# Experts of a language-model tower on TensorE: single steps against double steps

**Profile.** One profiled execution on the slowest core, in us unless ns is written; L12 is line 12 of the kernel. 1 busy time (PEld: TensorE's weight loads), 2 busy tenths in 40 slices (PEclk: granted clock), 3 DMA queues, 4 the chain that ended last, 5 costly groups with the idle time before them and its releaser, 6 DMA issues.

```text
span 593.9 us, 8251 instructions
## 1 busy us (share of the span) xinstructions
PE 534.8 (90%) x2798; PEld 279.4 (47%) x2798; DVE 413.9 (70%) x1114; ACT 381.5 (64%) x619; POOL 16.9 (3%) x29
## 2 busy tenths in 40 slices
PE   1898899999999997779999999999847999999995
PEld 1555685334333333656666676666524333333331
DVE  6887797566627555898999999999876336334343
ACT  0379746655666653448888887888734656765653
POOL 4060000000000000000000000000000000000000
PEclk9989998999999998979999999999988999999998
DMA  7910010422131313000000000000000312222220
GB/s 202 252 26 1 6 49 1 128 53 72 37 93 43 95 59 106 1 1 1 1 1 1 1 2 1 1 1 1 1 1 4 108 54 72 76 81 81 69 89 18
DMA packets 26840, 28.08 MB, mean 47 GB/s; under 512 B 12240, under 2 KB 17392, under 8 KB 26736
## 3 DMA queue, kind: packets, MB, share of 16 engines
q1 hardware_dynamic: 24496, 26.98, 16.1%
q10 hardware_dynamic: 2304, 0.58, 0.6%
HBM read 26.24 MB, written 1.31 MB: 46 GB/s over the span
## 4 chain that ended last, share of the span: by engine, by line
PE 51%; DVE 32%; issue 6%; ACT 6%; DMA 3%; SPq 1%; DVEq 0%; ACTq 0%
PE bank L1509 21%; PE bank L1520 20%; DVE l1mom L1240 3%; DVE Xs L1233 3%; DMA Ph<-in_itok 2%; PE bank L1355 2%; DVE Xn L1265 2%; DVE small L1201 2%; DVE Cen L1246 2%; DVE Mm L1226 1%; DVE ksm L1170 1%; DVE Ph L1195 1%; DVE small L1189 1%; ACT Hd L735 1%; PE bank L1422 1%
## 5 line engine op out<-in xcount | busy, mean ns | idle before, releaser
L647 ACT ACTIVATE Hd<-bank,b1all 128x512 f32<-128x512 f32 x256 | 154.9, 688 | 89.0 <-PE bank L1509 88.9
L1520 PE MATMUL bank<-Hd,w2m 128*64 128x512 f32 x512 | 123.7, 605 | 0.9 <-DVE Rest L1084 0.9
L1084 DVE SCALAR_TENSOR_TENSOR Tmp<-bank,b2col,Wb 128x512 f32<-128x512 f32 x56 | 42.0, 750 | 105.7 <-PE bank L1520 104.8
L1520 PEld LDWEIGHTS bank<-Hd,w2m 128*64 128x64 f32 x512 | 31.2, 136 | 85.9 <-issue 80.3
L1509 PE MATMUL bank<-Ph,w1m 64*128 64x512 f32 x256 | 65.2, 628 | 1.3 <-DVE Sc L1015 1.3
L1509 PE MATMUL bank<-XT,w1m 64*128 64x512 f32 x256 | 65.3, 625 | 0.0
L735 ACT ACTIVATE Hd<-bank,lvecs 128x512 f32<-128x512 f32 x64 | 38.7, 688 | 3.3 <-PE bank L1678 3.1
L1509 PEld LDWEIGHTS bank<-XT,w1m 64*128 64x128 f32 x256 | 23.0, 190 | 37.5 <-issue 18.9
L1629 PE MATMUL bank<-bd,XT 128*128 128x128 f32 x256 | 35.9, 285 | 5.2 <-ACT Hd L735 5.1
L1629 PEld LDWEIGHTS bank<-bd,XT 128*128 128x128 f32 x256 | 32.0, 196 | 17.8 <-ACT Hd L735 16.8
L1088 DVE TENSOR_TENSOR Rest<-Rest,Tmp 128x512 f32<-128x512 f32 x56 | 38.7, 692 | 1.9
(11 more groups left out here) (212 smaller groups left out, 825.6 us busy)
## 6 DMA issues: line engine op xcount, KB each, us to landing
Wb<-gate_rows SPq DMA_DIRECT2D x128, 128.0 KB, 2.9
Ph<-in_x SPq DMA_DIRECT2D x4, 512.0 KB, 9.3
Ph<-in_itok SPq DMA_DIRECT2D x4, 384.0 KB, 10.0
w1m<-in_w1e SPq DMA_DIRECT2D x1, 1028.0 KB, 19.2
w2m<-in_w2e SPq DMA_DIRECT2D x2, 512.0 KB, 13.7
w1m<-in_w1e SPq DMA_DIRECT2D x1, 1024.0 KB, 5.5
out<-Hs SPq DMA_DIRECT2D x16, 64.0 KB, 2.1
Hd<-in_w1all SPq DMA_DIRECT2D x1, 512.0 KB, 15.0
```

The lines of the kernel that those rows point to most:

```text
L647: ac.activation(Hd[:, st.ring, k // 2, k % 2, :], bank[k][:, :], func, bias=b1all[:, st.m, st.e, k // 2:k // 2 + 1]).then_inc(up_read, 1)
L1084: ve.scalar_tensor_tensor(dst, bank[st.down_bank][:, :], b2, Wb[:, st.t % RING, :], ALU.add, ALU.mult).then_inc(down_read, 1)
L1520: ins = te.matmul(bank[st.down_bank][h * D:(h + 1) * D, :], w2m[:, st.e, hc * D:(hc + 1) * D], Hd[:, st.ring, hc, h, :], start=(hc == 0), ...
```

**Timings so far.**

| | us |
|---|---|
| median of 3 runs | 600.17 (596.51 to 604.88) |
| span of the profiled execution | 593.9 |
| first mixture, first up to last down | 92.5 to 229.5 |
| the four layers | 229.5 to 458.6 |
| second mixture, first up to last down | 458.6 to 587.2 |

**Reference program.**

```
hidden[e] = act(x @ W1[e] + b1[e])          # 64 -> 256; gelu in the first mixture, relu in the second
y        += gate[e] * (hidden[e] @ W2[e] + b2[e])   # 256 -> 64
```

**Patch.** It touches the two mixtures and nothing else.

- PE's order: before the down of an even n come two ups, `ahead(m, n)`: U1 U2 D0 D1 U3 U4 D2 D3 ... U29 U30 D28 D29 U31 D30 D31. The side work stays behind the down of its n, so at an even n it lies between the two downs. ct of the first mixture moves from n = 14 to 13, that of the second from 12 to 11.
- PSUM: the ups and the side work take banks in turn from six, 0 1 2 3 6 7 (`plan.next`); the downs keep 4 and 5. Each use waits for the reading of the use before it in its bank.
- The gelu rows have three buffers, n % 3; the third lies in `onehot`, which is dead by then.
- On ACT `weights_out(0, 0)`, `xt_out`, `turned_out`, `tanh_gap` and so on move by one step so that they fit the order. On DVE `mixed` moves from n = 10, 18, 26 to 9, 17, 25; the norms and the routing stay at their n (2 x `layernorm` at n = 5 and 18, `routed` 10, `route_weights` 12).

```diff
+    def next(self, key):
+        self.add(key, UP_BANKS[self.turn % len(UP_BANKS)])
+        self.turn += 1
...
+UP_BANKS = (0, 1, 2, 3, 6, 7)
+
+BESIDE = (
+    {0: (("ct", 0, 0), ("ct", 0, 1)), 2: (("xt", 1, 2), ("xt", 1, 3)), 4: (("o0", 2), ("o0", 3)),
+     8: (("xm", 0, 2), ("xm", 0, 3)), 9: (("at", 0, 0),), 10: (("gate", 0, 1),), 11: (("xe", 0, 2), ("xe", 0, 3)),
+     13: (("ct", 0, 2), ("ct", 0, 3)), 17: (("at", 0, 1),), 25: (("at", 0, 2),)},
+    {1: (("xm", 1, 2), ("xm", 1, 3)), 4: (("gate", 1, 1),), 9: (("at", 1, 0),), 11: (("ct", 1, 2), ("ct", 1, 3)),
+     17: (("at", 1, 1),), 25: (("at", 1, 2),)},
+)
...
-        self.ring = n % 2
-        self.down_bank = 5 - self.ring
+        self.ring = n % 3
+        self.down_bank = 5 - n % 2
...
         def bank_free(key):
-            b, n = use[key]
-            if n:
-                nc.tensor.wait_ge(psum_free[b], n)
-            return bank[b]
+            old = plan.before[key]
+            if old is not None:
+                if old[0] == "up":
+                    _, m, n, k = old
+                    nc.tensor.wait_ge(up_read, 4 * (STEPS * m + n) + k + 1)
+                else:
+                    taken(nc.tensor, old)
+            return bank[use[key][0]]
...
+        def hidden_rows(st):
+            if st.ring == 2:
+                return onehot[:, :, :, :].rearrange("p a b c -> p (a b c)").bitcast(F32)[:, 0:4 * GC].rearrange(
+                    "p (c h t) -> p c h t", c=2, h=2)
+            return Hd[:, st.ring, :, :, :]
...
                 if n == 0:
                     retrieved(3)
                     tanh_gap(0, 0)
-                if n == 1:
+                if n == 2:
                     weights_out(0, 0)
-                if n == 3:
+                if n == 4:
                     xt_out(1, 2)
                     xt_out(1, 3)
-                if n == 9:
+                if n == 10:
                     turned_out(0, 2)
                     turned_out(0, 3)
                 if n == 12:
                     operand_out(2)
                     operand_out(3)
-                if n == 13:
                     tanh_gap(0, 1)
-                if n == 15:
+                if n == 14:
                     weights_out(0, 1)
...
+                if n == 9:
+                    mixed(0, 0)
                 if n == 10:
-                    mixed(0, 0)
                     routed(0, 1)
...
+                if n == 17:
+                    mixed(0, 1)
                 if n == 18:
-                    mixed(0, 1)
                     mixed_in(0, 0)
                     layernorm(4, 0, Hs, Xs)
...
                 for k in range(4):
                     hs = slice(k % 2 * D, (k % 2 + 1) * D)
-                    if not st.very_first:
-
-                        pe.wait_ge(up_read, 4 * st.t + k - 3)
-                    te.matmul(bank[k][:, :], w1m[hs, st.e, k // 2 * P:(k // 2 + 1) * P],
+                    dst = bank_free(("up", st.m, st.n, k))
+                    te.matmul(dst[:, :], w1m[hs, st.e, k // 2 * P:(k // 2 + 1) * P],
...
             def experts_in(m):
 
-                for b in range(6):
-                    pe.wait_ge(psum_free[b], use["before experts", m][b])
...
+            def ahead(m, n):
+
+                if n % 2 == 0:
+                    up(Step(m, n + 1))
+                    if n + 2 < STEPS:
+                        if n + 2 in (8, 16, 24):
+                            operand_in(m, (n + 2) // E)
+                        up(Step(m, n + 2))
+
             for n in range(STEPS):
-                if n + 1 < STEPS:
-                    if n + 1 in (8, 16, 24):
-                        operand_in(0, (n + 1) // E)
-                    up(Step(0, n + 1))
+                ahead(0, n)
                 down(Step(0, n))
...
-                if n == 14:
+                if n == 13:
                     turn_weights(0, 1)
```

**Forecast.** TensorE was taken to bound the mixtures. From a span of 593.9 us, savings of 9.4 and 0.6 and costs of 0.3, 1.0 and 1.3 gave 586.5; with 6.3 added, 592.8, predicted as 593 us, range 588 to 601.

**Outcome.** The kernel now needs 1.4% less time.

The changed kernel takes 590.57 us in the median of 4 runs (588.52 to 593.48), before 600.57 us (596.51 to 604.88): a ratio of 0.9861, 95% interval 0.9814 to 0.9908. Measured again beside 12 runs of before it takes 592.49 us (7 runs, 588.89 to 593.77) against 596.56, ratio 0.9911 (0.9877 to 0.9945). So it is 0.9% to 1.4% faster. The span of the profiled run is 586.8 us where before has 593.9; I had worked out 586.5.

What follows compares the result with a forecast made beforehand.

Steps and rivals of the forecast that it cites:

- The saving per seam: In both mixtures, two ups together save 0.20 us and two downs together 0.15 us; 9.4 us in all.
- Rival 1: In both mixtures only the ends of a form are saved, 5.0 in place of 9.4: 597.2 us; chance 0.20.
- rival 3: In the mixtures the 0.35 us belongs to each half step, whatever stands before it: 602.2 us; chance 0.13.
- The two waits: In the first mixture TensorE waits 1.0 us for the gates before ct, and 1.3 us before D21.
- Rival 2: In the first mixture both added waits don't appear, and bank ties cost nothing: 590.2 us; chance 0.13.
- The ties: Second ups behind a `turn_back` result need its bank just as VectorE has read it; 0.3 us for five places.
- A late tanh: In the first mixture `tanh_gap(0, 1)` makes gelu 13 late by under 1 us, covered before D13, so costs nothing.
- the slower rival: ScalarE paces the second up of each pair, about 1.0 us for each of 30 pairs: 623 us; chance 0.04.
- The start of the first mixture: The gates' chain moves back by 1.72 us, D2 to 111.98; the gain of 0.20 was already counted.
- The start of the second: With six banks U1 of the second mixture waits for none; at most 1.0 us less, 0.6 taken.
- The sum: Whole span: 593.9 less 9.4 and 0.6, plus 0.3, 1.0 and 1.3, gives 586.5 us.
- From span to time: The median of the runs lies 6.3 us above the whole kernel's span, so the time is 592.8 us.

Runs made afterwards that it cites:

- norm_odd: The changed kernel with the norm of the first half, layernorm(4, 0), at n = 19 instead of n = 18; one run took 589.47 us.
- both mended versions: all_mended and sum_early: the changed kernel with the norm, ct and the tanh of the routing moved later; 586.63 and 584.92 us.
- four_banks: The changed kernel with the ups on four banks (0 to 3) and the side work on 6 and 7; 620.64 us, ratio 1.0371.
- two_rows: The changed kernel with two buffers for the gelu rows in place of three; one run of 588.3 us.
- all_mended: The changed kernel with norm at n = 19, ct at n = 14, tanh behind step 13, lone side key's bank one place later; 586.63 us, ratio 0.9821.
- sum_early: The changed kernel with norm, ct and tanh moved later, and VectorE reading a lone side bank between the weighing's multiply and add; 584.92 us, ratio 0.9793.
- again: The changed kernel once more, unaltered, against before; 592.49 us, ratio 0.9911.

**Why the prediction was right, and where it wasn't.**

**The saving per seam: right.** 0.21 us for ups and 0.16 for downs, against 0.20 and 0.15. Rival 1, that only the ends are saved, falls with the loads at 0.43 us across the seam; rival 3, that each half step costs it anyway, with the pairs at 3.63 and 3.58, and with the step back at 3.78 when the single order runs on the same banks.

**The two waits: right in place, a little small.** 1.10 us before ct (1.0 forecast), 1.23 before D21 (1.3). Counted by what the rows of TensorE lose against a pair of 3.58 it is 1.18 and 1.46 (155.01 to 159.77; 186.77 to 191.81). The second loses more because it also breaks a pair of downs and takes its seam; `norm_odd` gave back 1.46. Rival 2 falls.

**The ties: mis-sized.** I gave 0.3 us (0 to 1) for a bank that VectorE has read at 2.42 us when TensorE is due at 2.41. The rows gave 0.16, 0.17 and 0.17 us behind the finished groups of the first mixture, 0.25, 0.16 and 0.16 in the second and 0.36 behind the router's scores there: 1.43 us. In the five places with 0.16 or 0.17 VectorE's read ends within 0.01 us of when TensorE is due, as I had worked out, and the pair still lost 0.16. In the other two it ends 0.09 and 0.20 us after that (501.42 for 501.33; 486.15 for 485.95) and the pair lost 0.25 and 0.36: the lateness and another 0.16. I had counted five places; there are seven.

**A late tanh: wrong.** "`tanh_gap(0, 1)` stands before gelu 13 on ScalarE and makes it late by under 1 us; D13, behind U14 and D12 (3.5 us), covers it." Gelu 13 started 1.50 us after U13's start and not 1.16:

```profile
152.65 2.41 ACT L683 ACTIVATE Hd<-bank,b1all 128x512 f32<-128x512 f32 x4
```

I looked for who needs the gelu's rows, but the second up of the same pair needs its banks, with the 0.31 us to spare that I had worked out two paragraphs before, and 0.34 was gone. It cost 0.23 us (3.86 against 3.63) and was gone in both mended versions. That is the slower rival at one place of 30; at all of them, with four banks, it costs what `four_banks` shows.

**The start of the first mixture: a term left out.** I named the waits of `experts_in` in the change and gave them no price. They held U0 for 0.7 to 0.9 us. In the two traces U1 came 1.49 us earlier, at 97.31 where before has it at 98.80, as U0 took 0.47 less too. That part is not the change's: the same kernel run again has U0 at 3.72 us, longer than before, at a lower granted clock. D2 came at 110.41 (before 110.26) with U4 done already. I had 111.98 without that gain, and 111.98 - 1.49 = 110.49.

**The start of the second: 0.4 of 0.6.** From U0 to U3 it is 11.56 us (456.10 to 467.66) where before has 12.31 (458.61 to 470.92); 0.75 less, of which two seams hold 0.37. The size is uncertain. The same stretch takes 10.45 us in `norm_odd`, where the granted clock is 1.00 throughout it; in before and after it is 0.50 for two of the first microseconds.

**The sum: right, but so close in part by luck, through errors of opposite sign.** 9.4 + 0.6 - 2.6 = 7.4 forecast, 7.1 in the spans. Left out on the one side is the start of the first mixture, on the other the ties and the tanh (1.66 instead of 0.3). One of my signs was itself wrong: the first mixture was to be "4 to 5 us shorter", but my own terms give it 4.3 of seams less 2.3 of waits, so 2; it was 1.53 without what lies before U0. The second was to be about 5 shorter and was 4.61.

**From span to time: wrong.** I set 6.3 us between a span and the median of the runs. The runs of after give 588.52 for a span of 586.8, so 1.7 lies around a span, and the rest of the 6.3 was that the profiled run of before was a quick one among its fellows. It did not matter for a difference.

**The order doesn't need the third buffer**, as `two_rows` shows.

The Trainium skill (TensorEngine Tiling (Array Packing), Key Properties) has the drain at a change of tiling mode, and the cost of 0.35 us for a change there and back fits. The same skill (TensorE: Matmul & The Clock Gate) lets weight loads be pulled ahead of running matmuls, and the loads at 0.43 us over the seams of after agree. That this stops at a wait not yet satisfied would explain the rows of this case, where D31's first loads of the earlier trace rows and the second ups behind a lone key were late; no run here tests it by itself.

**What to carry to other kernels.**

Where two forms of matmul alternate and each change shows one or two tenths of a microsecond between weight loads, group the steps by form; count how many side steps split the groups, for each takes its share of the saving back. Before that, put the reads of each bank beside the time at which its next writer is due: a margin of 0.3 us was enough here, one of 0 was not (and one of 0.05, in `all_mended`, by the plan, was not either), and any side copy on the reading engine has to be charged against that margin, not only against who needs its output. When the writer's order is changed, the readers' orders have to be moved with it: copies that came a step late cost 5.6 us of the first mixture (142.71 against 137.15).

**What the runs showed of the hardware.**

A wait that is satisfied just as its matmul is due is not free: the pair of ups loses 0.16 us, most of what its seam is worth (0.21). It loses the lateness on top when the bank comes 0.09 or 0.20 us late, and nothing when the bank was read 0.72 us before it was due (`sum_early`).

The runs of one kernel spread from 588.5 to 593.8 us. Between the two that are profiled the difference of 5.2 us in the spans lies mainly (4.3) in the layers, and the clock differs where these end. The same code, after and `again`, in 440 to 456 us (engines' busy time and counts, then the granted clock in the column behind POOL):

```profile
440.00:456.00 16.00, 11.24 (x60) 7.92 (x60) 8.94 (x26) 7.04 (x11) 0.00 (x0) 0.82 0.00 1
```

```profile
440.00:456.00 16.00, 12.47 (x46) 8.73 (x48) 7.71 (x24) 5.86 (x9) 0.00 (x0) 0.51 0.00 0
```

At 0.51 TensorE is at the lower of its two levels, 1.2 GHz, nearly all of that time, and at 0.82 it is at the higher one, 2.4 GHz, for the larger part. Why it falls there in one run and not in another stays open. `norm_odd` shows the same in its layers (233.10 us, with the first mixture 2.03 us shorter than after). For changes of 1% a median of few runs says less than the lengths of the stages that were changed.
